# Second layer: new orders of work, and a wait for a landing at each third scatter

**Trace summary.** How to read it: one execution, slowest core, us unless ns; L and a number is a source line. 1 busy time by engine, 2 the same in 40 slices (tenths; PEclk the granted TensorE clock), 3 DMA queues, 4 the chain that set the end, 5 groups by cost and what they waited for, 6 DMA issues and landing times.

```text
span 635.3 us, 17798 instructions
## 1 busy us (share of the span) xinstructions
PE 506.9 (80%) x7459; PEld 350.0 (55%) x7459; DVE 430.1 (68%) x849; ACT 225.6 (36%) x427; POOL 216.1 (34%) x179
## 2 busy tenths in 40 slices
PE   5627889988989898885589835999978989989872
PEld 4514666675757575663274301754566766656762
DVE  7997778686878787875268567878721224655787
ACT  3032536254544544351313233322322225324560
POOL 4773121304040404045511774182431111222660
PEclk9576999899999999999558955999967899999976
DMA  8233624161433332201101622466633433202307
GB/s 233 57 104 93 200 78 139 61 190 52 131 98 103 101 121 63 75 11 37 34 1 31 167 80 83 117 181 183 182 108 96 116 97 108 61 13 66 86 23 198
DMA packets 78416, 63.17 MB, mean 99 GB/s; under 512 B 10096, under 2 KB 71440, under 8 KB 78336
## 3 DMA queue, kind: packets, MB, share of 16 engines
q1 hardware_dynamic: 68416, 51.25, 28.4%
q0 software_dynamic: 3296, 7.02, 3.5%
q10 hardware_dynamic: 6624, 3.76, 2.2%
HBM read 44.42 MB, written 12.90 MB: 90 GB/s over the span
## 4 chain that ended last, share of the span: by engine, by line
PE 64%; DVE 12%; issue 9%; ACT 5%; another core or an unknown queue 3%; POOL 3%; DMA 2%; ACTq 0%; SPq 0%; DVEq 0%
PE ps L949 7%; PE ps L1051 6%; PE ps L877 6%; PE ps L917 5%; PE ps L910 4%; PE ps L885 3%; ACT BIG L1688 3%; POOL xs L1872 3%; PE ps L735 2%; PE ps L825 2%; PE ps L803 2%; DVE small L1239 2%; PE ps L784 2%; PE ps L772 2%
## 5 line engine op out<-in xcount | busy, mean ns | idle before, releaser
L1888 POOL TENSOR_TENSOR BIG<-BIG,small 128x2048 f32<-128x2048 f32 x14 | 50.6, 3632 | 180.5 <-DVE small L1215 180.4
L1949 POOL DMA_INDIRECT home<-BIG x39 | 40.4, 1035 | 122.2 <-ACT BIG L1813 118.3
L949 PE MATMUL ps<-BIG 128*32 128x512 f32 x256 | 42.9, 660 | 19.9 <-issue 19.9
L1051 PE MATMUL ps<-BIG 128*128 128x128 f32 x312 | 46.6, 300 | 4.7 <-ACT BIG L1632 2.1
L1051 PEld LDWEIGHTS ps<-BIG 128*128 128x128 f32 x312 | 41.6, 208 | 10.2 <-issue 6.4
L877 PEld LDWEIGHTS ps<-BIG 128*128 128x128 f32 x368 | 44.7, 192 | 3.4 <-issue 0.2
L1239 DVE TENSOR_REDUCE small<-ps 128x8 f32<-128x1024 f32 x32 | 37.7, 1219 | 11.1 <-PE ps L803 11.1
L877 PE MATMUL ps<-BIG 128*128 128x128 f32 x368 | 44.8, 275 | 0.0
L1202 DVE TENSOR_REDUCE small<-ps 128x64 f32<-128x1024 f32 x32 | 39.0, 1218 | 7.7 <-PE ps L772 7.7
L1207 DVE TENSOR_TENSOR BIG<-ps,small 128x1024 f32<-128x1024 f32 x32 | 39.2, 1225 | 1.1
L1688 ACT ACTIVATE BIG<-ps 128x1024 f32<-128x1024 f32 x32 | 31.1, 1023 | 23.4 <-remote 15.4
(11 more groups left out here) (270 smaller groups left out, 1140.3 us busy)
## 6 DMA issues: line engine op xcount, KB each, us to landing
BIG<-in_w SPq DMA_DIRECT2D x23, 512.0 KB
BIG<-in_w SPq DMA_DIRECT2D x23, 256.0 KB
BIG<-in_wg SPq DMA_DIRECT2D x39, 128.0 KB
BIG<-in_wu SPq DMA_DIRECT2D x39, 128.0 KB
BIG<-in_wd SPq DMA_DIRECT2D x39, 128.0 KB
BIG<-BIG SPq DMA_DIRECT2D x64, 71.4 KB
rows<-BIG SPq DMA_DIRECT2D x39, 72.0 KB, 3.5
BIG<-rows ACTq DMA_DIRECT2D x39, 72.0 KB, 2.2
```

What stands on the lines that cost most here:

```text
L949: t = e.matmul(bank(s[:2])[32 * i:32 * i + 32, :], LG[:, i, g, :], x, start=(g == 0), stop=(g == 7))
L1051: t = e.matmul(bank(s)[:, i:i + 128], WT[(NTL[0] + j) % NWT][:, i:i + 128], XsT[(NTL[0] + j) % 2], start=True, stop=True)
L1888: e.tensor_tensor(v, v, bc_last(zz[i], 16), ALU.mult).then_inc(p_ready, 1)
L1949: e.indirect_dma_start(YSd[1], bass.IndirectOffsetOnAxis(ap=XR[j % NXR][:, 128:129].bitcast(I32), axis=0), YS[J % 3], None).then_inc(d_hom ...
```

**Old kernel.**

| | before |
|---|---|
| time, median of 3 | 637.68 us |
| the profiled execution: its own time, its span | 637.1 us, 635.3 us |
| TensorE busy | 506.9 us (80%) |
| VectorE busy | 430.1 us (68%) |
| ScalarE busy | 225.6 us (36%) |
| GpSimd busy | 216.1 us (34%) |
| mean granted TensorE clock, of full speed | 0.878 |
| 32 scatters of the second layer, first start to last start | 346.6 to 388.5 us |
| a load of a tile of sorted rows, 72 KB, issue to landing | 2.2 us |

**Computes.**

```python
xn = _layernorm(x)
# attention: three causal convolutions of q, k, v; a delta rule in chunks of 32;
# two more causal filters of v (3 and 31 taps, fir_s and fir_l); a gated mix of the four
o = p_ctx[..., 0:1] * fir_s + p_ctx[..., 1:2] * fir_l + p_ctx[..., 2:3] * delta_out + p_val[..., None] * v
attn = _rmsnorm(o, norm_w).reshape(b, l, H * DV) @ W_o
# experts: 8, each row goes to its two best
weights, indices = jax.lax.top_k(softmax(xn @ router_kernel_DE), 2)
ffn = sum_over_two(softmax(weights) * (silu(xn @ gating[e]) * (xn @ up[e])) @ down[e])
x = x + attn + ffn
```

**Modification.** The lists of TensorE, VectorE, ScalarE, GpSimd and SyncE for the second layer are replaced by others with the same steps in another order (TensorE's with other banks). GpSimd's scatters 2, 5, 8, ... 29 of the 32 each wait until the scatter just ahead has landed. TensorE's, GpSimd's and SyncE's beginnings and the wait:

```diff
 TWO_PE = """
-beta@1234 pj.2.0@0 ds.1@1 pj.0.0@3 pj.1.0@2 pj.2.1@4 pj.1.1@5 pj.2.2@6 pj.2.3@7 pj.0.1@0 pj.1.2@1 pj.1.3@2 pj.0.2@4 fl.0.0@3 pj.0.3@5 fs.0@6
-fl.0.1 fl.0.2 fl.0.3 fs.1@0 gr.1@7 gr.3@1 gr.0@2 h1.0@4 h1.1@5 gr.2@4 h1.2@3 g1.0@2 g1.1@6 gr.4@5 h1.3@7 y1.0@0 g1.2@4 g1.3@2 y1.1@3 y1.2@7
...
+beta@1234 pj.2.0@0 ds.1@2 pj.0.0@1 pj.1.0@3 pj.1.1@5 pj.0.1@2 pj.2.1@4 pj.2.2@6 pj.2.3@7 pj.1.2@0 pj.0.2@1 pj.1.3@4 pj.0.3@6 fl.0.0@3 fl.0.1
+fs.0@5 fl.0.2 fs.1@2 gr.1@7 gr.3@1 fl.0.3 h1.0@0 h1.1@4 gr.0@6 gr.2@0 h1.2@3 g1.0@5 g1.1@6 gr.4@4 h1.3@3 y1.0@2 g1.2@5 y1.1@0 g1.3@7 y1.2@3
...
 TWO_SP = """
-stack.0.0 stack.0.1 stack.0.2 stack.0.3 stack.1.0 stack.1.1 stack.1.2 stack.1.3 x1.0 x1.1 x1.2 x1.3 stack.2.0 x1.4 x1.5 stack.2.1 x1.6 x1.7 x1.8
...
+stack.0.0 stack.0.1 stack.0.2 x1.0 x1.1 stack.0.3 stack.1.0 x1.2 stack.1.1 stack.1.2 x1.3 stack.1.3 stack.2.0 x1.4 x1.5 x1.6 x1.7 x1.8 stack.2.1
...
             name_rows(0, 0, NT)
+            def landed(n):
+                return (d_first[(n - 1) // 8], 16 * ((n - 1) % 8 + 1)) if n <= NT else (d_scat[1], 16 * (n - NT))
+
             for s in steps(TWO_POOL):
                 k = s[0]
                 if k == "scatter1":
...
                     w.wait_ge(ids_ready, 3 + 2 * kk * (n // 8 + 1))
+                    if s[1] % 3 == 2:
+                        w.wait_ge(landed(s[1]))
                     scatter(1, kk, n, XN1, d_scat[1] if kk else d_first[n // 8])
```

More of the change, by code:

```diff
@@ L127 @@
 TWO_PE = """
-beta@1234 pj.2.0@0 ds.1@1 pj.0.0@3 pj.1.0@2 pj.2.1@4 pj.1.1@5 pj.2.2@6 pj.2.3@7 pj.0.1@0 pj.1.2@1 pj.1.3@2 pj.0.2@4 fl.0.0@3 pj.0.3@5 fs.0@6
-fl.0.1 fl.0.2 fl.0.3 fs.1@0 gr.1@7 gr.3@1 gr.0@2 h1.0@4 h1.1@5 gr.2@4 h1.2@3 g1.0@2 g1.1@6 gr.4@5 h1.3@7 y1.0@0 g1.2@4 g1.3@2 y1.1@3 y1.2@7
-gr.5@5 h1.4@6 h1.5@0 y1.3@1 g1.4@4 gr.6@3 gr.7@6 fl.1.0@2 g1.5@0 h1.6@5 fl.1.1 h1.7@3 h1.8@5 fl.1.2 y1.4@4 g1.6@7 y1.5@6 g1.7@0 fl.1.3 y1.6@4
-h1.9@1 g1.8@3 fl.2.0@6 h1.10@7 h1.11@0 y1.7@2 g1.9@5 fl.2.1 fl.2.2 g1.10@7 h1.12@1 y1.8@4 fs.2@3 g1.11@0 fl.2.3 y1.9@2 y1.10@4 h1.13@5 g1.12@4
@@ L132 @@
[L132 to L139, removed]
@@ L140 @@
-y1.30@6 g1.31@3 r1.6.1@5 g1.32@2 ro.6.1@1 lg.2@6 r1.6.0@4 ha.3.0@5 y1.31@7 ro.6.0@0 ha.3.1@6 h1.33@3 rs.6.0@4 rs.6.1@7 hid.3.0 ha.4.0@2 r0.7.1@4
-hid.3.1 r0.7.0@0 h1.34@7 g1.33@5 lg.3@0 y1.32@1 r1.7.0@7 g1.34@6 h1.35@1 ha.4.1@3 g1.35@4 r1.7.1@0 ro.7.0@1 y1.33@6 y1.34@1 h1.36@7 ro.7.1@5
-g1.36@5 hid.4.0 hid.4.1 h1.37@0 h1.38@4 y1.35@6 lg.4@1 g1.37@7 g1.38@2 y1.36@0 y1.37@3 y1.38@6 fin.0.0@5 fin.0.1@4 fin.1.0@1 fin.1.1@7
+beta@1234 pj.2.0@0 ds.1@2 pj.0.0@1 pj.1.0@3 pj.1.1@5 pj.0.1@2 pj.2.1@4 pj.2.2@6 pj.2.3@7 pj.1.2@0 pj.0.2@1 pj.1.3@4 pj.0.3@6 fl.0.0@3 fl.0.1
@@ new lines @@
+fs.0@5 fl.0.2 fs.1@2 gr.1@7 gr.3@1 fl.0.3 h1.0@0 h1.1@4 gr.0@6 gr.2@0 h1.2@3 g1.0@5 g1.1@6 gr.4@4 h1.3@3 y1.0@2 g1.2@5 y1.1@0 g1.3@7 y1.2@3
+gr.5@6 h1.4@1 y1.3@5 g1.4@7 h1.5@2 gr.6@4 gr.7@1 g1.5@6 fl.1.0@0 h1.6@2 g1.6@3 h1.7@7 fl.1.1 fl.1.2 y1.4@1 g1.7@6 h1.8@4 fl.1.3 y1.5@2 y1.6@5
+g1.8@1 fl.2.0@7 h1.9@2 g1.9@6 h1.10@3 y1.7@0 g1.10@4 h1.11@5 h1.12@1 fl.2.1 g1.11@3 y1.8@2 fl.2.2 h1.13@1 fs.2@5 fl.2.3 y1.9@0 h1.14@4 g1.12@6
+h1.15@2 y1.10@5 fl.3.0@7 y1.11@0 h1.16@5 fl.3.1 h1.17@3 fl.3.2 y1.12@1 g1.13@0 g1.14@6 bi.0@1 bi.1@4 bo.0@2 y1.13@0 bo.1@6 g1.15@1 h1.18@5 bi.2@4
@@ new lines @@
+g1.16@0 h1.19@2 bi.3@6 bo.2@3 h1.20@4 h1.21@6 y1.14@1 bi.4@3 bo.3@1 bo.4@0 y1.15@3 y1.16@5 g1.17@0 r1.0.0@5 h1.22@1 fl.3.3 rs.0.0@5 g1.18@2
+r0.1.0@0 y1.17@5 g1.19@7 h1.23@3 bi.5@2 h1.24@4 h1.25@5 bi.6@0 bo.5@6 h1.26@7 r1.1.0@2 g1.20@0 y1.18@6 bo.6@2 y1.19@1 g1.21@6 ro.1.0@1 bi.7@0
+ro.0.0@3 y1.20@2 g1.22@1 bo.7@0 h1.27@4 rs.1.0@6 g1.23@3 r1.0.1@2 r0.2.0@0 fs.3@6 rs.0.1@1 r0.1.1@2 h1.28@6 y1.21@0 h1.29@1 r1.2.0@0 ro.0.1@3
+g1.24@2 r1.1.1@5 y1.22@0 rs.2.0@3 rs.1.1@5 ha.0.0@7 r0.2.1@0 ro.1.1@3 y1.23@0 g1.25@5 r1.2.1@2 ha.0.1@3 y1.24@4 rs.2.1@5 hid.0.0 g1.26@2 r0.3.0@0
@@ new lines @@
+hid.0.1 g1.27@5 r1.3.0@4 r0.3.1@3 ro.2.0@7 y1.25@0 lg.0@4 y1.26@6 r1.3.1@0 g1.28@7 rs.3.0@2 ro.2.1@5 rs.3.1@1 g1.29@0 r0.4.0@3 r0.4.1@6 ha.1.0@2
+h1.30@1 r1.4.1@6 y1.27@3 r1.4.0@4 rs.4.1@5 ha.1.1@7 y1.28@4 ro.3.1@6 ro.3.0@4 g1.30@1 rs.4.0@3 ha.2.0@0 r0.5.1@6 r0.5.0@5 y1.29@1 r1.5.0@4
+r1.5.1@5 hid.1.0 ro.4.0@3 hid.1.1 ro.4.1@2 lg.1@3 ro.5.1@1 ro.5.0@7 h1.31@4 rs.5.0@5 rs.5.1@6 ha.2.1@3 r0.6.0@2 hid.2.0 r0.6.1@6 h1.32@7 y1.30@1
+hid.2.1 g1.31@5 r1.6.1@7 g1.32@4 ro.6.1@0 r1.6.0@6 lg.2@1 h1.33@5 y1.31@3 h1.34@0 ro.6.0@2 ha.3.0@7 rs.6.0@3 ha.3.1@6 hid.3.0 rs.6.1@1 ha.4.0@2
@@ L143 @@
+hid.3.1 r0.7.0@5 g1.33@3 lg.3@1 r0.7.1@4 r1.7.0@0 y1.32@7 h1.35@5 g1.34@6 g1.35@4 r1.7.1@0 ro.7.0@5 y1.33@1 h1.36@6 y1.34@3 ha.4.1@7 ro.7.1@0
+y1.35@5 h1.37@3 hid.4.0 h1.38@6 g1.36@1 hid.4.1 lg.4@0 g1.37@4 g1.38@2 y1.36@7 y1.37@5 fin.0.0@0 y1.38@3 fin.0.1@6 fin.1.0@1 fin.1.1@4
 """
 TWO_DVE = """
-beta ds.1 cv.0.0 cv.1.0 cv.1.1 cv.0.1 cv.0.2 cv.1.2 cv.1.3 lh.0 lh.1 l2.0 kn.0 l2.1 kn.1 kt.0.1 vh kt.0.0 be cv.0.3 kb.0 kt.1.0 kb.1 qq gr.0
-kt.1.1 g1.0 gr.1 gr.2 gr.3 g1.1 g1.2 gr.4 g1.3 gr.5 g1.4 gr.6 gr.7 din g1.5 sub.2 sub.3 sub.4 sub.5 sub.6 sub.7 g1.6 sub.8 g1.7 sub.9 g1.8 sub.10
@@ L148 @@
[L148 to L151, removed]
@@ L152 @@
-ro.5.0 ro.4.1 rs.5.1 ro.5.1 rs.5.0 ga.2 ht.1 ht.2 r0.6.1 pq.1 r1.6.1 r0.6.0 cb.1 g1.31 r1.6.0 lg.2 pr.2 ht.3 ro.6.1 ro.6.0 ga.3 rs.6.0 g1.32
-rs.6.1 cs.1 pq.2 r0.7.0 cb.2 r0.7.1 r1.7.0 nm.1 lg.3 g1.33 g1.34 pr.3 r1.7.1 ro.7.0 cs.2 ro.7.1 ga.4 g1.35 pq.3 nm.2 ht.4 cb.3 cs.3 lg.4 g1.36
-pr.4 g1.37 nt.1 g1.38 nm.3 pq.4 cb.4 nt.2 cs.4 fin.0.0 nm.4 nt.3 nt.4 fin.0.1 back1.0.0 back1.0.1 fin.1.0 fin.1.1 back1.1.0 back1.1.1
+beta ds.1 cv.0.0 cv.1.0 cv.1.1 cv.0.1 cv.1.2 cv.0.2 cv.1.3 lh.0 lh.1 l2.0 kn.0 l2.1 be kn.1 cv.0.3 kt.0.1 vh kb.0 kt.1.0 kt.0.0 qq gr.0 kb.1
@@ new lines @@
+kt.1.1 g1.0 gr.1 g1.1 gr.2 g1.2 gr.4 gr.3 g1.3 g1.4 gr.5 gr.6 gr.7 din g1.5 sub.2 sub.3 sub.4 sub.5 sub.6 g1.6 sub.7 sub.8 sub.9 g1.7 g1.8 sub.10
+sub.11 sub.12 sub.13 g1.9 g1.10 sub.14 g1.11 g1.12 sub.15 dout.0 g1.13 g1.14 bo.0 bo.1 dout.1 g1.15 bo.2 g1.16 bo.3 bo.4 g1.17 r1.0.0 rs.0.0
+g1.18 r0.1.0 g1.19 bo.5 r1.1.0 bo.6 g1.20 ro.1.0 g1.21 ro.0.0 rs.1.0 bo.7 g1.22 r1.0.1 r0.2.0 rs.0.1 r0.1.1 g1.23 r1.2.0 ro.0.1 r1.1.1 rs.2.0
+rs.1.1 g1.24 r0.2.1 ro.1.1 ht.0 g1.25 r1.2.1 ga.0 rs.2.1 r0.3.0 r0.3.1 r1.3.0 g1.26 ro.2.0 lg.0 g1.27 r1.3.1 rs.3.0 pr.0 rs.3.1 r0.4.0 r0.4.1
@@ new lines @@
+pq.0 ro.2.1 r1.4.1 g1.28 cb.0 g1.29 r1.4.0 cs.0 ro.3.0 rs.4.1 ro.3.1 rs.4.0 nm.0 ga.1 g1.30 r0.5.1 r0.5.0 r1.5.0 nt.0 ro.4.0 r1.5.1 lg.1 pr.1
+ro.4.1 ro.5.1 rs.5.1 rs.5.0 ro.5.0 ga.2 pq.1 ht.1 r0.6.0 r0.6.1 ht.2 r1.6.1 cb.1 r1.6.0 g1.31 g1.32 ro.6.1 lg.2 pr.2 ht.3 ro.6.0 rs.6.0 ga.3 cs.1
+pq.2 rs.6.1 nm.1 r0.7.0 lg.3 r0.7.1 r1.7.0 g1.33 cb.2 r1.7.1 g1.34 pr.3 g1.35 ro.7.0 cs.2 ro.7.1 ga.4 pq.3 nm.2 cb.3 lg.4 cs.3 g1.36 pr.4 g1.37
+nt.1 g1.38 nm.3 pq.4 ht.4 cb.4 nt.2 cs.4 fin.0.0 nm.4 nt.3 nt.4 fin.0.1 back1.0.0 fin.1.0 back1.0.1 fin.1.1 back1.1.0 back1.1.1
@@ L155 @@
 """
 TWO_ACT = """
[L158 to L165, removed]
@@ L166 @@
-g1.34 h1.35 y1.33 y1.34 g1.35 x1.38 h1.36 pr.3 nm.2 hid.4.0 hid.4.1 h1.37 g1.36 h1.38 g1.37 y1.35 nm.3 g1.38 y1.36 y1.37 pr.4 y1.38 nr.3 nm.4
-nr.4 px.1
+pj.2.0 pj.1.0 pj.1.1 pj.2.1 pj.0.0 sl.1.0 sl.1.1 pj.1.2 pj.0.1 beta pj.1.3 sl.0.0 pj.2.2 pj.0.2 sl.1.2 sl.0.1 sl.1.3 lh.0 qs.0 pj.2.3 l2.0 lh.1
+pj.0.3 l2.1 sl.0.2 sl.0.3 qs.1 x1.0 x1.1 x1.2 h1.0 fs.0 fl.0 fs.1 x1.3 x1.4 g1.0 h1.1 x1.5 x1.6 x1.7 h1.2 g1.1 h1.3 g1.2 x1.8 y1.0 g1.3 h1.4 y1.1
+x1.9 h1.5 g1.4 h1.6 y1.2 g1.5 x1.10 y1.3 g1.6 y1.4 h1.7 y1.5 x1.11 y1.6 x1.12 g1.7 x1.13 fl.1 h1.8 x1.14 g1.8 h1.9 h1.10 x1.15 y1.7 g1.9 x1.16
@@ new lines @@
+h1.11 g1.10 h1.12 g1.11 y1.8 fs.2 fl.2 y1.9 g1.12 x1.17 y1.10 x1.18 h1.13 x1.19 y1.11 y1.12 x1.20 h1.14 g1.13 h1.15 bi.0 g1.14 x1.21 bi.1 h1.16
+y1.13 g1.15 x1.22 g1.16 bi.2 h1.17 bi.3 y1.14 x1.23 bi.4 h1.18 x1.24 y1.15 y1.16 g1.17 h1.19 fl.3 g1.18 h1.20 x1.25 y1.17 g1.19 x1.26 bi.5 h1.21
+x1.27 bi.6 g1.20 h1.22 y1.18 y1.19 h1.23 x1.28 g1.21 bi.7 h1.24 g1.22 y1.20 g1.23 x1.29 fs.3 y1.21 h1.25 h1.26 g1.24 y1.22 x1.30 g1.25 y1.23
+h1.27 y1.24 x1.31 hid.0.0 hid.0.1 g1.26 y1.25 x1.32 h1.28 g1.27 x1.33 h1.29 g1.28 y1.26 g1.29 pr.0 x1.34 h1.30 y1.27 y1.28 nm.0 g1.30 hid.1.0
@@ L168 @@
+x1.35 hid.1.1 y1.29 pr.1 h1.31 h1.32 y1.30 px.0 hid.2.0 hid.2.1 x1.36 g1.31 g1.32 x1.37 y1.31 pr.2 h1.33 h1.34 hid.3.0 nm.1 hid.3.1 g1.33 y1.32
+x1.38 h1.35 g1.34 g1.35 y1.33 pr.3 y1.34 h1.36 nm.2 hid.4.0 hid.4.1 h1.37 g1.36 h1.38 y1.35 g1.37 nm.3 y1.36 y1.37 g1.38 pr.4 y1.38 nr.3 px.1
+nm.4 nr.4
 """
@@ L172 @@
 scatter1.13 scatter1.14 scatter1.15 scatter1.16 scatter1.17 scatter1.18 scatter1.19 scatter1.20 scatter1.21 scatter1.22 scatter1.23 scatter1.24
-scatter1.25 scatter1.26 scatter1.27 scatter1.28 scatter1.29 scatter1.30 scatter1.31 y1.0 qq y1.1 y1.2 y1.3 y1.4 y1.5 y1.6 y1.7 y1.8 clear y1.9
-y1.10 y1.11 y1.12 y1.13 vh y1.14 y1.15 y1.16 y1.17 y1.18 y1.19 y1.20 y1.21 y1.22 y1.23 y1.24 y1.25 y1.26 y1.27 cb.0 nm.0 y1.28 y1.29 cb.1 y1.30
-cb.2 y1.31 y1.32 nm.1 y1.33 y1.34 cb.3 nm.2 y1.35 y1.36 y1.37 y1.38 cb.4
```

(7 more changed lines are left out.)

**Forecast.** The prediction took TensorE, running its list in order, to bound the second layer. 638 us plus 6 for the later first tile minus 3 taken back gave about 641 us; it predicted 640.5 us, range 628 to 651 us.

**Effect.** The edit hardly moved the run time (+0.46%).

The changed kernel took 641.07 us (median of 30 runs) against 636.77 us of the kernel before (30 runs): a ratio of 1.0046, 95% interval 1.0023 to 1.0068, slower by a little under half a per cent. The ratio and its interval go by the fast runs of both kernels alone, the two medians by all 30, so the quotient of the medians is a little larger.

A forecast was written before the change was run, and what follows sets the result against it.

The forecast's parts named there:

- What each wait costs: GpSimd, second layer's scatters: each of ten waits adds 2.0 - 0.3 = 1.7 us, 17 us in all.
- a lone landing: One scatter's rows arriving in the second layer: put at 2 us, with 3.2 us from the first layer as upper bound.
- That TensorE's starving goes: TensorE's long filter, second layer: most of the starving from 362 us on, single passes 2 to 3.5 us apart, should go.
- The filter's end: TensorE, second layer: the filters are done before 385 us instead of 400 us.
- The prediction's reading: TensorE's starving beside GpSimd's back-to-back scatters: read as instructions that arrive late behind the scattered rows.
- The first tile, 6 us later: TensorE's first transpose of sorted rows, second layer: near 410 us against 403.8 us, after all 32 scatters landed and the load.
- the end of the scatters: GpSimd, second layer: the last scatter ends near 406 us instead of 389.5 us.
- The 3 us taken back later: Second layer: some 3 of the 6 us return, with VectorE ahead with the attention and TensorE's idle 6.4 of 50 us shrinking.
- The lead of VectorE: Second layer: VectorE will be ahead with the attention, part of the reason for taking back some 3 us.
- The sum: Whole kernel: 638 + 6 - 3, about 641 us.

**Why the prediction was right.**

**The main cause.** The ten waits lengthen the 32 scatters from 41.9 to 57.1 us, and the first expert tile needs all of them landed while TensorE's list is in order; TensorE stands idle 15.0 us ahead of that tile. The old lists with the ten waits took 1.012 of the time before (interval 1.004 to 1.020), the new lists with thirty waits 1.043 (1.032 to 1.054), with the ten of the change 1.0046 (1.0023 to 1.0068), with five 0.9951 (0.9903 to 0.9998) and with none 0.998 (0.9929 to 1.0031). So the new lists by themselves move nothing that could be measured, and the loss comes with the waits.

**What each wait costs: right.** The prediction took a lone landing at 2 us and so 1.7 us for each wait, 17 us in all. Measured are 19.3 us of waiting less ten times 0.3 us, 16.3 us. From the first scatter's start to the last one's it is 15.2 us more, since two scatters took longer in the kernel before (1.90 and 1.69 us) and only one does now (1.60 us). The last landing was shorter than thought: ScalarE's queue issued its first load 1.36 us after the end of the last scatter (401.96 to 403.32 us), 2.3 us after its start. The Trainium skill, page "DMA: Bandwidth & Descriptors", section "Anatomy of one DMA — SWDGE (gpsimd) path", gives about 2.0 us plus bytes / 436e3 for a DMA issued by GpSimd; an estimate by it for 73,728 bytes is 2.2 us, and the shortest landings of the trace agree, if they are counted from the scatter's start (2.30 to 3.54 us for those that the changed kernel waits for). The Trainium skill, page "Perfetto Trace Analysis", section "DMA Instruction — SWDGE (GPSIMD)", says that such an instruction's end in the profile is the end of descriptor generation and not of the transfer; the 1.36 us behind it agree.

**That TensorE's starving goes: right.** The prediction held that with the waits TensorE no longer issues its filter passes one by one with idle time between them. Those single passes (19.9 us of idle time with "issue" ahead in the kernel before) are gone with the ten waits, with either lists, and are there without them. The filter's end was put before 385 us instead of 400 us; it came at 390.2 us, because the new list has its last quarter behind a gram step for which VectorE was ready only at 383.9 us. The prediction's reading, that instructions arrive late behind the scattered rows, was not tested, and one view of the profile speaks against it in its plainest form. These are the packets of the instruction queues in the kernel before, from 362 to 394 us and from 394 to 420 us (packets, MB, share):

```profile
q14 instruction: 1, 0.01, 0.1%
q8 instruction: 5, 0.08, 1.3%
```

Nothing moved on q8 between 342 and 399 us, so the starving fell wholly into a time without its packets, and 34 passes in a row ended it at 392.9 us, before the next one; the one packet on q14 came at 387 us, between two of the single passes. So no packet of these queues ends the starving. For which engine each packet is, the profile doesn't say, and what TensorE waited for stays open.

**The first tile, 6 us later: a little too large.** It was 4.1 us later, counted from the second layer's first instruction (75.9 against 71.8 us). (In clock time the difference was 1.4 us, because the first layer of that execution, unchanged code, ended 2.7 us earlier.) Two terms were too large: the end of the scatters moved by 15.2 us and not by 16.5 us, and from the end of the last scatter to the first transpose it took 3.2 us and not 4.2 us. The 15 us became 4 us because the kernel before could not use its early rows: there ScalarE's queue issued the first load 5.9 us later behind the last scatter than it does now, and TensorE came to the tile 7.0 us after that issue, against 1.8 us now. The change exchanged one wait of TensorE for another that is a little longer.

**The 3 us taken back later: not borne out.** The lead of VectorE was to shorten the rest. VectorE lost that lead: it stood 19.7 us, until 408.3 us, for a gram step that the new list puts behind the first tile. From the first tile to the end the layer took 234.6 us against 231.5 us, where the prediction has 3 us less; TensorE's idle time from 420 to 470 us shrank by 1.1 us only. How long the rest is by itself stays open: it was 228.7 to 234.9 us in six profiled executions, one of each kernel, in no order of the waits, and the same new lists gave 234.6 us with ten waits, 228.8 us with five and 228.7 us with thirty.

**The sum.** Forecast were 6 - 3 = 3 us more; measured are 4.30 us between the medians, and 2.9 us by the ratio (0.46% of 636.77 us). The path and the price of a wait were right. That the sum came so close owes something to luck: the first tile was taken 2 us too late, the give-back of 3 us did not show, and the two errors partly cancelled.

**What to carry to other kernels.**

A wait that relieves one engine is worth it only as long as what it delays isn't needed sooner than the relieved engine gets to it: here five waits left TensorE 1.83 us idle ahead of the first tile, ten left 15 us, and thirty 41.5 us. Find both arrivals, that of the data and that of the engine in its list, and place the wait between them; what the earlier one gains is lost: with the new lists and no waits the first rows were loaded 15.9 us sooner than with ten, and TensorE took them only 5.5 us sooner. Count from the changed stage's own first instruction when a stage ahead of it varies by more than the change is worth.

**What the runs showed of the hardware.**

While GpSimd issued scatters back to back, one each 1.27 us, TensorE came down to single instructions, even though the DMA queues were far from full. In the kernel before it issued one pass every 2 to 3.5 us from 362 to 393 us, at a DMA share of 0.34 and then 0.21 (PE, PEld, DVE, ACT, POOL, clock, DMA share, GB/s):

```profile
362.00:374.00 12.00, 3.92 (x11) 0.57 (x5) 4.25 (x7) 2.31 (x5) 9.26 (x12) 0.74 0.34 97
374.00:390.00 16.00, 6.00 (x6) 0.64 (x5) 15.13 (x18) 6.93 (x9) 12.48 (x13) 0.50 0.21 68
```

VectorE was busy for 15.13 of 16 us in the second of these stretches, so not every engine is held. Nor did the first scatter start it: TensorE's passes came without gaps for 16.6 us behind the first scatter's start in the kernel before, and the first gap with "issue" came 22.8 us behind it with the new lists and no waits; it ended 3.4 and 3.9 us behind the end of the last scatter. With a wait for a landing at each third scatter there were no such single filter passes, and with one at each sixth only gaps of up to 0.5 us, though TensorE then had fewer passes to issue beside the scatters. What the starved engine waits for is not in the profile, and no run told it apart.
